# LN1's normalization moved behind all four masks on VectorE, and the dispatch send moved one step later on GpSimd

### Which function is being tuned?

```python
h = layernorm(x) * (1 + ca) + sa
q, k, v = split(h @ qkv_w + qkv_b)              # 16 heads of 8
qp, kp = relu(q @ proj), relu(k @ proj)         # 64 features a head
context = sum_m qp * cumsum(kp * v); norm = sum_m qp * cumsum(kp)
x = x + ga * ((context / (norm + 1e-6)) @ out_w + out_b)
h = layernorm(x) * (1 + cb) + sb
e = argmax(h @ gate_w.T + gate_b + expert_bias) # one expert a token
x = x + gb * (relu(h @ w1[e] + b1[e]) @ w2[e] + b2[e])
```

### Which lines change?

VectorE makes masks 2 and 3 before the LN1 rows instead of after them. TensorE's x transpose goes behind the key features, the projection and both natural-key groups, and ScalarE's `hT` goes behind the second half of the keys. GpSimd sends the rows of tile n-4 instead of n-3, at the same place of its step (behind the split, ahead of the payload copies); the last step sends two tiles.

```diff
+            def send(t, k):
+                pool.wait_ge(s["rank_steps"], 4 * t + 4)
+                pool.wait_ge(s["h_steps"], 2 * t + 2)
+                pool.wait_ge(s["payload_done"], 2 * t + 2)
+                pool.wait_ge(s["ln2_steps"], 5 * t + 1)
+                settled(pool)
+                g.indirect_dma_start(out=dispatch[:, :], out_offset=bass.IndirectOffsetOnAxis(ap=slot_i[k][:, 0:1], axis=0),
+                                     in_=stage[k][:, :], in_offset=None).then_inc(scattered[k], 16)
...
-                if exists(-3):
-                    t, k = n - 3, (u - 3) % 4
...
-                    g.indirect_dma_start(out=dispatch[:, :], ...
+                if exists(-4):
+                    send(n - 4, (u - 4) % 4)
+                if isinstance(n, int) and n == LAST:
+                    send(n - 3, (u - 3) % 4)
                 if exists(-1):
# ScalarE
                     keys(0)
+                if exists(1):
+                    keys(1)
                 if exists(3):
...
                     a.activation(hT[:, :], f_ps[:, 1, 3 * P:4 * P], ACT.Identity, scale=caT_g(grp(3)),
                                  bias=saT_g(grp(3))).then_inc(s["hT_done"], 1)
-                if exists(1):
-                    keys(1)
# VectorE
                 if exists(0):
                     mask(1)
+                if exists(0):
+                    mask(2)
+                    mask(3)
                 if exists(3):
...
                     v.tensor_scalar(xn1[:, par, :], x_in[k][:, :], mv1[:, 0:1], std1[:, 1:2],
                                     ALU.subtract, ALU.mult).then_inc(s["ln1_steps"], 1)
-                if exists(0):
-                    mask(2)
-                    mask(3)
# TensorE
+                if exists(1):
+                    natural_keys(0)
+                    key_features(0)
+                    key_features(1)
+                if exists(-1):
+                    pe.wait_ge(s["onT_done"], n)
+                    mm(m_ps[:, P:2 * P], onT[:, :], wo_g[:, grp(-1), :], start=True, stop=True).then_inc(s["proj_ready"], 1)
+                if exists(1):
+                    natural_keys(1)
                 if exists(3):
...
                     tp(f_ps[:, 1, 3 * P:4 * P], xn1[:, (u + 3) % 2, :]).then_inc(s["xT_ready"], 1)
-                if exists(1):
-                    natural_keys(0)
-                    key_features(0)
-                    key_features(1)
-                if exists(-1):
-                    pe.wait_ge(s["onT_done"], n)
-                    mm(m_ps[:, P:2 * P], onT[:, :], wo_g[:, grp(-1), :], start=True, stop=True).then_inc(s["proj_ready"], 1)
-                if exists(1):
-                    natural_keys(1)
```

More of the change, by code:

```diff
@@ L1079, in natural_keys @@
                     last.then_inc(s["kf_ready"], 1)
[L1080 to L1087, removed]
                 if exists(1):
@@ L1097, in step @@
                     natural_keys(1)
+                if exists(3):
+                    if exists(-2):
+                        pe.wait_ge(s["h2T_done"], n - 1)
+                    wait(pe, s["state_done"], 2 * n)
+                    wait(pe, s["qkv_ready"], n + 3)
+                    pe.wait_ge(s["ln1_steps"], 4 * (n + 3) + 4)
+                    tp(f_ps[:, 1, 3 * P:4 * P], xn1[:, (u + 3) % 2, :]).then_inc(s["xT_ready"], 1)
                 if exists(0):
```

### What did one profiled run look like?

One profiled execution on the slowest core, in us unless ns is written; L12 is line 12 of the kernel. 1 busy time (PEld: TensorE's weight loads), 2 busy tenths in 40 slices (PEclk: granted clock), 3 DMA queues, 4 the chain that ended last, 5 costly groups with the idle time before them and its releaser, 6 DMA issues.

```text
span 777.2 us, 34046 instructions
## 1 busy us (share of the span) xinstructions
PE 696.9 (90%) x10144; PEld 597.4 (77%) x10144; DVE 620.9 (80%) x2346; ACT 509.4 (66%) x1380; POOL 399.9 (51%) x745
## 2 busy tenths in 40 slices
PE   4998799999999999999999999999998189999993
PEld 1487688887888788878878788788886089999992
DVE  6756488888888888888888888888887658888882
ACT  1266477767777777777767776777774067777771
POOL 2223344555455445544554455445543337777795
PEclk9999799999999999999999999999999579999997
DMA  2247533433343334333433343334331345555440
GB/s 72 64 115 174 151 99 93 119 96 94 90 115 99 92 96 111 99 93 102 111 92 95 94 117 92 95 100 111 92 90 55 117 137 143 137 145 142 127 137 14
DMA packets 118838, 81.99 MB, mean 105 GB/s; under 512 B 15887, under 2 KB 113441, under 8 KB 118800
## 3 DMA queue, kind: packets, MB, share of 16 engines
q1 hardware_dynamic: 111840, 63.20, 33.0%
q0 software_dynamic: 6528, 17.72, 6.7%
q10 hardware_dynamic: 432, 0.61, 0.2%
HBM read 49.87 MB, written 32.15 MB: 106 GB/s over the span
## 4 chain that ended last, share of the span: by engine, by line
PE 49%; DVE 24%; issue 14%; DMA 4%; SPq 4%; POOL 2%; DVEq 2%; ACT 1%; POOLq 0%; ACTq 0%
DVE scoresT L644 12%; PE ring L1139 8%; PE o_ps L1005 5%; PE o_ps L1149 4%; PE ring L988 4%; PE f_ps L1149 4%; PE f_ps L1105 3%; PE f_ps L945 3%; PE o_ps L998 2%; PE m_ps L1012 2%; PE m_ps L1095 2%; SPq L266 2%; DMA parts_dram<-parts 2%; PE m_ps L1014 2%; PE m_ps L1013 2%
## 5 line engine op out<-in xcount | busy, mean ns | idle before, releaser
L439 POOL DMA_INDIRECT dispatch<-stage,slot_i x64 | 66.4, 1038 | 238.7 <-DVE std L762 169.4
L644 DVE TENSOR_TENSOR scoresT<-ring,causal 128x512 f32<-128x512 f32 x256 | 163.3, 679 | 1.8 <-PE ring L980 1.6
L980 PE MATMUL ring<-qfT,kfT 64*128 64x128 f32 x2048 | 132.8, 280 | 0.0
L980 PEld LDWEIGHTS ring<-qfT,kfT 64*128 64x128 f32 x2048 | 120.5, 189 | 10.7 <-issue 10.7
L988 PE MATMUL ring<-stack,proj_st 96*128 96x128 bf16 x1024 | 101.2, 224 | 26.7 <-DVE scoresT L644 12.0
L988 PEld LDWEIGHTS ring<-stack,proj_st 96*128 96x128 bf16 x1024 | 65.3, 100 | 58.2 <-DVE scoresT L644 45.6
L511 ACT ACTIVATE qfT<-ring 128x512 f32<-128x512 f32 x128 | 75.8, 594 | 20.9 <-PE ring L988 20.8
L518 ACT ACTIVATE kfT<-ring 128x512 f32<-128x512 f32 x128 | 76.2, 597 | 14.1 <-PE ring L988 13.3
L474 POOL DMA_INDIRECT out_x<-spare,res_i x72 | 72.1, 1002 | 22.5 <-issue 19.5
L1005 PE MATMUL o_ps<-scoresT,vaug 128*32 128x128 f32 x2048 | 80.3, 275 | 0.0
L505 ACT ACTIVATE kf<-ring 128x512 f32<-128x512 f32 x128 | 68.2, 584 | 0.0
(11 more groups left out here) (200 smaller groups left out, 1820.2 us busy)
## 6 DMA issues: line engine op xcount, KB each, us to landing
parts_dram<-parts SPq DMA_DIRECT2D x192, 64.0 KB
stack<-parts_dram SPq DMA_DIRECT2D x64, 192.0 KB, 3.0
stack<-parts_dram SPq DMA_DIRECT2D x64, 128.0 KB, 3.1
xt<-dispatch SPq DMA_DIRECT2D x36, 200.0 KB, 2.5
qfT<-dispatch SPq DMA_DIRECT2D x36, 200.0 KB, 2.5
x_in<-in_L_attn_x SPq DMA_DIRECT2D x64, 64.0 KB, 2.5
stack<-parts_dram SPq DMA_DIRECT2D x64, 64.0 KB, 3.2
w_sb<-in_L_ffn_w SPq DMA_DIRECT2D x16, 256.0 KB
```

The source lines that it names most:

```text
L439: g.indirect_dma_start(out=dispatch[:, :], out_offset=bass.IndirectOffsetOnAxis(ap=slot_i[k][:, 0:1], axis=0), in_=stage[k][:, :], in_offs ...
L644: v.tensor_tensor(scoresT[:, 4 * k:4 * k + 4, :], ring[:, (base + k) % 4, :].rearrange("p (j t) -> p j t", j=4), causal[:, None, :].to_bro ...
L980: last = mm(ring[:, (base + 2 * G + h) % 4, P * (j % 4):P * (j % 4) + P], kfT[rows, j, :], qfT[u % 2][rows, j, :], start=True, stop=True, ...
```

### What were the times without the change?

| | |
|---|---|
| time, median of 3 runs | 776.19 us (775.41 to 779.57) |
| the profiled execution, its time and its span | 779.04 us, 777.2 us |
| PE busy | 696.9 us (90%) |
| DVE busy | 620.9 us (80%) |
| ACT busy | 509.4 us (66%) |
| POOL busy | 399.9 us (51%) |
| the chain that ended last | PE 49%, DVE 24%, issue 14%, DMA 4% |
| its largest line | masks, DVE scoresT L644, 12% |

### What was expected?

The path mask, key features, projection, LN2 was taken to bound the step, with LN1's rows on it without need. 35 us gain less 10 us charge gave net 25 of 776 us: 752 us, range 738 to 770.

### Faster or slower?

Faster: a run takes 3.9% less time than it did.

The changed kernel takes 745.92 us (median of 4 runs, 745.06 to 748.43) beside 775.80 us for the kernel before: a ratio of 0.9611, 95% interval 0.9571 to 0.9651, 30 us faster. The profiled execution took 745.27 us, its span is 743.5 us.

The account below looks back on a forecast made before the run.

Parts of the forecast that it names:

- LN1's rows put 0.59 us between the masks: VectorE, attention stage: LN1 rows part the mask pairs by 0.59 us, delaying key features, projection and LN2 without need.
- The bound of 35 us: VectorE's idle wait for the projection, 0.54 us a step over 64 steps, bounds the gain at 35 us.
- the charge of 10 us: x transpose behind the projection on TensorE, plus late start of LN2's first add: 0.16 us a step, 10 us lost.
- the send as a move without net effect: GpSimd's 1.03 us send, moved behind its split, slows LN1 normalization a little; about as much returns at the step's end.
- The rival path to a slower kernel: Send holds LN1 normalization most of 1.03 us every step; transpose and LN2 wait; kernel takes 782 us; slower given 0.10.

### Why was the prediction right, and where it was wrong?

**The main cause.** The kernel got faster by 30 us (775.80 to 745.92, ratio 0.9611), chiefly because VectorE makes masks 2 and 3 ahead of the LN1 rows. With that alone (and the orders on TensorE and ScalarE that belong to it; the send at its old place) the kernel took 754.58 us, 22 us less than before, and the 52 regular steps between tiles 8 and 60 took 423.3 us instead of 447.4. Those orders on TensorE and ScalarE without the masks' order took 778.85 us, 2 us more than before. So it is VectorE's queue that gave the 22 us, as the prediction said: LN1's rows put 0.59 us between the masks, TensorE's key features, the projection and LN2 waited behind them, and the rows themselves were not wanted until later.

**The bound of 35 us was met, in part by chance.** The prediction bounded the gain by VectorE's wait for the projection, 0.54 us a step. The 52 regular steps took 447.4 us before and 419.3 after, 0.54 us less each, and that wait went from 27.7 us in 51 steps to 0.5. But the two equal numbers are not the same time. VectorE's wait for TensorE at the start of a step grew from 0.17 to 0.45 us, so its waiting fell by 0.25 us a step. About as much came out of its work: its last operation of the step, `onehot` (the chosen expert as a row of eight), which the send had held up, fell from 579 to 342 ns. And the length of the step is now set elsewhere: in the step shown the chain stays on TensorE from the scores to the state's transposes (207.17 to 214.23 us), with no wait for a mask.

**Whether the charge of 10 us against it was too large stays open.** The prediction charged 0.16 us a step for the x transpose, which now stands in TensorE's busy stretch, and for the later start of LN2. With the masks in the old order, the new orders on TensorE and ScalarE cost 2 us (778.85 against 776.59). In the changed kernel the transpose is a piece of the chain, 0.12 us in the step shown, 8 us if that holds in all 64 steps (an estimate from that one step). LN2's later start shows no cost, as VectorE waits for TensorE at the start of each step anyway. Net of the charge the prediction gave the masks 25 us; they measured 22 with the send at its old place, and 31 (745.71 us) when GpSimd's split of q and k was also put ahead of one of its additions.

**The step that failed: the send as a move without net effect.** The prediction saw that the send would run into LN1's normalization, and it did: that operation takes 554 ns, against 346 where no operation of GpSimd runs beside it. It expected to get about as much back at the end of the step, and so nothing in sum; it did not count that the send, at its old place, holds back GpSimd's next split of q and k. But the send's move was worth about 9 us by the medians: 767.46 us with the send moved alone, against 776.59; 745.92 with both changes, against 754.58 with the masks alone. The reason differs between the two orders:

- With the masks in the old order, the chain ran through VectorE from the step's first operation to mask 3. The send no longer held up `onehot` at the step's end (579 ns became 342), and LN1's normalization, still ahead of masks 2 and 3 and so not beside the send, fell from 551 ns to 423. Three of the four steps of a round got shorter, by 0.33, 0.16 and 0.12 us, and one longer by 0.07; over the 52 regular steps that is 6.4 us (441.0 against 447.4). The bf16 parts of q and k reach TensorE through HBM, in a buffer called the stack; that was late in no step of the kernel before (its first reader started at most 0.93 us behind the first mask, with the send moved too), which leaves the shorter operations as the cause. That is argued, not tested one by one, and how the gain divides between the two stays open: a run that only took the send away from `onehot`, by placing it at the end of GpSimd's step, shortened one step in four by 0.4 us, lost 0.1 us in two others and took 774.05 us, but it also made the stack late (1.04 to 1.24 us in three steps of four).
- With the masks in the new order, `onehot` has no part in it that the runs show. The send at its old place delays GpSimd's LN2 output and with it the next split of q and k: SyncE, which sends the parts to HBM, waits 1.2 us a step for the split's cast there and 0.63 in the changed kernel. In the shorter steps the stack then came too late in one step of four: its first reader started 1.33 us behind the first mask instead of 0.92, and the step took 8.22 us instead of 7.89. Over the 52 regular steps that is 4 us (423.3 against 419.3). Another 3 us lie in one step behind tile 60, which took 10.98 us with a transfer to the stack of 4.86 us in its chain; why that one was slow stays open. Putting the split ahead of an addition that GpSimd did first, with the send still at its old place and `onehot` still at 582 ns, gave 745.71 us, the time of the whole change. Freeing `onehot` but leaving the split late took 761.48 us, no better than the 754.58 of the masks alone.

The forecast of 752 us was 6 us too high: the masks gave 22 us where it had 25, and the send 9 where it had nothing. The two misses partly cancel, so the time came closer than its account deserved.

**The rival path to a slower kernel** (782 us: the send holds LN1's normalization for most of its 1.03 us in each step) did not come about. The send was already under way when the normalization began (202.57 against 203.06 us), so the hold was 554 - 346 = 208 ns on average (346 ns is its length where no operation of GpSimd runs beside it), and VectorE had 0.45 us to spare.

### What carries over to other kernels?

When two engines hand a buffer back and forth, put nothing into the handing engine's queue between the hand-overs that is wanted only later; look for an operation in the middle of a block whose reader comes last, and for the same engine waiting further on. An idle stretch behind the moved work is a first measure of the gain, but look where the wait goes and whether the engine's own operations change their length: here 27.7 us of VectorE's waiting went, and its wait at the start of the steps grew from 8.0 to 23.2 us. When a step gets shorter, look again at the loops that had slack in the longer one: here the transfer through HBM was late in no step of the kernel before (8.43 to 8.89 us), and cost 0.3 us in one step of four at 7.9 us until the split that feeds it was moved forward.

### What did the runs show of the hardware?

GpSimd's indirect send, 1.03 us long in the trace, holds up some of VectorE's operations beside it. The tensor_scalar that makes `onehot`, 128x8, takes 579 to 586 ns on average in the kernels that send at the end of VectorE's step (675 to 682 in the three steps of four in which the two run side by side), and 341 to 343 in the others. LN1's tensor_scalar, 128x128, takes 554 ns beside the send, ends with it (203.62 and 203.60 us in one step), and takes 346 where nothing of GpSimd runs beside it. The send is not the only one that holds it: in the kernel before it took 551 ns beside GpSimd's split of q and k. The masks, which read one operand from PSUM, take 679 to 681 ns on average in all eight kernels, though in the changed kernel the last of them runs on beside the send (masks to 202.95, send from 202.57 us).

The Trainium skill, "SBUF — State Buffer", section "Who interferes with whom", says that GpSimd shares a pair of SBUF ports with VectorE, that tensor_scalar can enter a mode that needs that pair, and that the later of the two then waits for the whole instruction of the other. The normalization's end at the send's end agrees with it. By the same section an operation with at most one SBUF input, outside that mode, is not held up; the unchanged length of the masks agrees. With the masks in the new order such a hold cost no time that shows: the kernel took 745.92 us with LN1's normalization held up, and 745.71 with `onehot` held up instead and the split put first.
